# Gated cross-attention and FP4 feed-forward block: a looped schedule replaced by one written out, with 64-row score tiles and 32-column value tiles

## The chip, the cores and the metric

One core of one Trainium2 chip. The time is that of one execution on the device, in microseconds; the runs of the kernel before stand below. The engines are TensorE (PE), VectorE (DVE), ScalarE (ACT), GpSimd (POOL) and SyncE (SP, which issues most transfers here). Each takes its instructions in order and waits on semaphores.

## The reference

The input `x` has 2 x 1024 tokens of width 256, the context 2 x 77 tokens. With LN the layer norm without gain:

```
q  = LN(x) Wq + bq;   k, v = ctx Wk + bk, ctx Wv + bv         16 heads of 16
p  = softmax(q k^T / 4) over the 77 context tokens
x1 = x + tanh(g_xattn) * ((p v) Wo + bo)
y  = fp4(LN(x1))                    blocks of 16: scale = max|block| / 6,
                                    rounded to 0, .5, 1, 1.5, 2, 3, 4, 6
h  = silu(y fp4(Wg)^T) * (y fp4(Wu)^T)                        width 704
out = x1 + tanh(g_ffn) * (fp4(h) fp4(Wd)^T)
```

All in float32. Some products are done as sums of three single-pass products of rounded high parts and remainders (type fp32r); the others are float32 products, which PE runs as two passes, so that each shows as two matmuls in the trace.

## The kernel before

**Tiling.** The tokens make 16 tiles of 128 (`n`), and the two batches alternate. `p` is `n % 2`: nearly every buffer has two slots. For each tile, PE does this:

- `xn_T` turns the normalised tile (2 transposes), `q_proj` (L1710) projects it (4 products, 8 matmuls).
- `scores(n, p, g)` (L1641) makes the scores of four heads, `g` from 0 to 3, into PSUM bank `psS[g % 2]`: three fp32r matmuls with 128 rows (8 heads of 16) against a key matrix `kh`/`kl` that is zero outside of each head's own 16 rows. DVE takes the four maxima (`maxima`, L834), ACT four exponentials of 77 columns (`exps`, L407). The two banks alternate: group `g + 2` waits for the exponentials of group `g`.
- `probs_T` turns the 16 x 77 = 1232 probabilities of a token as ten chunks of 128 (10 transposes, in parts of 4, 4 and 2), ACT copies them into `pT`.
- `values` (L1680) multiplies each chunk, as the stationary operand, with a block of three heads' values and a column of ones for each (51 columns): 10 products, 20 matmuls. The ones give the sums of the exponentials. `att_norm` (DVE, L938) divides; `att_T` turns the result (2), `attention_out` (L1749) projects it (4 matmuls).
- DVE, POOL and ACT add the residual, normalise and quantise to FP4; `x_T` turns it (2), `gate_up` (L1660) does 18 fp32r matmuls into banks `psG`, ACT and DVE make `h`, DVE, POOL and ACT quantise it (`h_scale` to `h_quant`), `hidden_T` turns it (6) and `down_all` (L1782) multiplies (6 products, 12 matmuls) into `psO[1]`.

**What sets the order.** Each engine has its list written out by hand: `head()`, a loop `run(iteration, engine)` of 3 trips with two tiles each (L264; `FIRST_LOOP, TRIPS = 7, 3`), and `tail()`. In an iteration `i` PE does the scores of tile `i`, the attention of `i - 1`, gate and up of `i - 4` and down of `i - 5` (`LAG = 2`). The waits for a free PSUM bank follow from that pattern (`free`, L245). `done_apart` (L240) puts a one-column memset of `scratch` ahead of some DVE instructions.

Ahead of the tiles the weights are quantised on the chip, in five pieces (`weights_scale` to `weights_q`), turned by PE (`weights_T`, `weights_dT`), and the keys and values are prepared. SP stores each tile when `d_out` says that it is done (L334).

Of the kernel before, what the change touches and what calls it, by code (L numbers as in the profile page):

```python
# [27 lines left out]
SLOTS = 3  # L59
VW = HD + 1  # L60
# [8 lines left out]
XQ_AT = 7  # L69
LAG = 2  # L70
FIRST_LOOP, TRIPS = 7, 3


def head_base(c):

    return min(c * P // S, NH - SLOTS)


def constants():
    ident = np.eye(P, dtype=np.float32)  # L80
    row = np.arange(P)
    kmask = (row[:, None] // HD == np.arange(HPC)[None, :]).astype(np.float32)
    vmask = np.zeros((P, SC, SLOTS, VW), np.float32)
# [4 lines left out]
    return ident, kmask, vmask.reshape(P, SC * SLOTS * VW)  # L88


def build(nc, x, ctx, g_x, g_f, Wq, bq, Wk, bk, Wv, bv, Wo, bo, Wg, Wu, Wd, ident_c, kmask_c, vmask_c, out):
    with ExitStack() as st:
# [3 lines left out]
        def sem(name):  # L96
# [6 lines left out]
        vblk = sb("vblk", [P, B, SC, SLOTS * VW])  # L103
# [15 lines left out]
        scratch = sb("scratch", [P, 6])  # L119
        ctxs = sb("ctxs", [S, B, D])  # L120
        ctxT = sb("ctxT", [P, KC, B, S])
        rows = sb("rows", [S, SLOTS * S])
# [34 lines left out]
        att = sb("att", [P, 2, D])  # L157
# [5 lines left out]
        xn2 = sb("xn2", [P, D])  # L163
        xm = sb("xm", [P, XB])
        xs = sb("xs", [P, XB])
        xr = sb("xr", [P, XB])
        xa = sb("xa", [P, D])
        xc = sb("xc", [P, D], BF16)
        xneg = sb("xneg", [P, D])
# [6 lines left out]
        hm = sb("hm", [P, HB])  # L176
# [8 lines left out]
        psS = [st.enter_context(nc.psum_tensor(f"psS{b}", [P, 512], F32)) for b in range(2)]  # L185
# [28 lines left out]
        (b_pT, b_pTs, b_pv, b_rc, b_at, b_atT, b_atTs, b_wo, b_x1, b_st, b_mv, b_ve, b_rstd, b_xn, b_max,  # L214
         b_scale, b_inv, b_a, b_c, b_t, b_r, b_q) = [
            sem(n) for n in ("b_pT", "b_pTs", "b_pv", "b_rc", "b_at", "b_atT", "b_atTs", "b_wo", "b_x1",
# [5 lines left out]
        z_step = [sem(f"z_step{k}") for k in range(len(PARTS))]  # L222
        z_c, z_q, z_hT, z_hTs = [sem(n) for n in ("z_c", "z_q", "z_hT", "z_hTs")]
# [7 lines left out]
        def live(n):  # L231

            return not isinstance(n, int) or 0 <= n < TILES

        def done(eng, s, per, n, k=None):

            if not isinstance(n, int) or n >= 0:
                eng.wait_ge(s, per * n + (per if k is None else k))

        def done_apart(eng, s, per, n, col):  # L240

            done(eng, s, per, n)
            eng.memset(scratch[:, col:col + 1], 0.0)

        def free(eng, *readers):  # L245

            for s, per, n, k in readers:
                if live(n):
                    return done(eng, s, per, n, k)

        def just(i, k):

            return isinstance(i, int) and i == k

        def Xt(n):
            return X[:, n * D:(n + 1) * D] if isinstance(n, int) else X[:, bass.ds(n * D, D)]
# [6 lines left out]

        def run(iteration, eng):  # L264
# [5 lines left out]
        Z_BANKS = (psT[0], psT[1], psS[1])  # L270

        def hidden_banks(n):

            return (psS[1], psS[0]) if just(n, LAST - 2) or just(n, LAST - 1) else (psT[1], psT[0])
# [30 lines left out]
        def _(sp):  # L305
# [28 lines left out]
            def store(n, b):  # L334

                done(sp, d_out, 1, n)
                if isinstance(n, int):
                    dst = ov[:, n // 2, b, :]
                else:
                    dst = ov[:, bass.ds(n // 2, 1), b, :].rearrange("p t d -> p (t d)")  # L340
                sp.dma_start(dst, Xt(n)).then_inc(d_st, 16)

            def iteration(i, par):
                store(i - 6, par)

# [9 lines left out]
        def _(act):  # L355
# [13 lines left out]
            def values_out(b):  # L369

                act.wait_ge(s_v, B)
                act.activation(vs[:, b], psO[1][0:S, b * D:(b + 1) * D], ACT.Copy).then_inc(s_vs, 1)
# [18 lines left out]
            def weights_hi(t):  # L391
                k, lo, hi = W_BANKS[t]
                act.wait_ge(w_T, t + 1)
                for r0, r1, to in w_parts(lo, hi):
                    ins = act.activation(wgh[:, k, to:to + r1 - r0], psG[t % 2][:, r0 - lo:r1 - lo], ACT.Copy)
                ins.then_inc(w_hi, 1)

            def weights_down(t):
# [20 lines left out]
            def xn_out(n, p):  # L419
# [1664 lines left out]
```

## Time and profile before

| | |
|---|---|
| runs | 299.64, 299.47, 296.88 us; median 299.47 |
| profiled execution | span 297.4 us, 5649 instructions; the median of the runs is 2.1 us above this span |
| busy share of the span | PE 91%, weight loads 81%, DVE 84%, ACT 55%, POOL 44% |
| chain that ended last | PE 46%, DVE 16%, issue 16%, POOL 15%, DMA 2%, ACT 2% |
| memory traffic | 28 GB/s over the span |

The span runs from the first to the last instruction on the core. A busy time is the union of an engine's instructions; those of PE overlap, since matmuls are pipelined, and the end of one is modelled. "PEld" is PE loading the stationary operand. The chain of waits is followed back from the last instruction, at each step to what released it.

### The profile page before, as it was taken

The numbers are of one execution on the slowest core, as the hardware profiler recorded it, in microseconds if no ns is written. First come the engines' busy times: TensorE is split into PE (matmuls) and PEld (weight loads), VectorE is DVE, ScalarE is ACT, GpSimd is POOL, SyncE is SP. The second block draws the span as 40 slices with busy tenths as digits, with TensorE's granted clock in tenths as the row PEclk, the third lists the DMA queues.
The fourth block names the chain that finished last, engine by engine and source line by source line (L and its number), as shares of the span: only waits on it lengthen the run. The fifth ranks groups of instructions, "written<-read, shape, count | busy, mean of one in ns | idle before, by whom it ended". The sixth has DMA issues, their size and how long they took to land.

```text
span 297.4 us, 5649 instructions
## 1 busy us (share of the span) xinstructions
PE 271.2 (91%) x1634; PEld 239.6 (81%) x1634; DVE 249.3 (84%) x713; ACT 164.9 (55%) x534; POOL 132.3 (44%) x161
## 2 busy tenths in 40 slices
PE   3499996899999999999999999999999999859876
PEld 2349995899999898898989898988897998648654
DVE  1767759899999698787878787879999998999991
ACT  1145367689686547575757575655665664332321
POOL 0564527543438332354545444456444437433710
PEclk9999999899999999999999999999999999999979
DMA  4991000000000000000000000000000000000001
GB/s 100 320 367 48 1 1 0 2 0 2 2 1 2 18 2 18 3 19 0 18 0 18 0 18 0 18 0 20 1 20 1 18 2 19 0 18 2 18 18 35
DMA packets 9051, 8.54 MB, mean 29 GB/s; under 512 B 1580, under 2 KB 8775, under 8 KB 9031
## 3 DMA queue, kind: packets, MB, share of 16 engines
q1 hardware_dynamic: 7255, 7.50, 8.0%
q10 hardware_dynamic: 1776, 0.79, 1.0%
q8 instruction: 10, 0.16, 0.2%
q14 instruction: 10, 0.08, 0.1%
HBM read 6.19 MB, written 2.10 MB: 28 GB/s over the span
## 4 chain that ended last, share of the span: by engine, by line
PE 46%; DVE 16%; issue 16%; POOL 15%; DMA 2%; ACT 2%; SPq 0%; POOLq 0%; DVEq 0%; ACTq 0%
PE psO L1694 8%; PE psT L1700 8%; PE psO L1686 8%; POOL ha L1473 5%; POOL hq L1476 5%; PE psO L1717 4%; DVE ha L880 3%; PE psG L1609 3%; DMA X<-in_x 2%; PE psS L1652 2%; PE psG L1673 2%; PE psG L1677 2%; PE psG L1672 2%; PE psS L1655 2%; PE psS L1658 2%
## 5 line engine op out<-in xcount | busy, mean ns | idle before, releaser
L413 ACT ACTIVATE probs<-psS,negmax 128x77 f32<-128x77 f32 x256 | 60.5, 341 | 11.2 <-DVE negmax L836 11.2
L1694 PE MATMUL psO<-wdT,hT 128*128 128x256 f32 x192 | 46.5, 393 | 2.9 <-DVE X L884 2.2
L1694 PEld LDWEIGHTS psO<-wdT,hT 128*128 128x128 f32 x192 | 36.1, 196 | 9.7 <-DVE X L884 2.8
L1672 PE MATMUL psG<-wgh,xqh 128*128 128x512 f32 (+1 forms) x96 | 38.7, 404 | 4.2 <-DVE h L853 2.9
L1686 PE MATMUL psO<-vblk,pT 128*128 128x51 f32 x320 | 38.9, 274 | 0.5 <-DVE X L884 0.5
L1686 PEld LDWEIGHTS psO<-vblk,pT 128*128 128x128 f32 x320 | 38.4, 195 | 0.9 <-DVE X L884 0.9
L1473 POOL TENSOR_TENSOR ha<-hc,ha 128x704 f32<-128x704 bf16 x15 | 23.7, 1582 | 33.5 <-DVE ha L880 33.5
L1673 PE MATMUL psG<-wgl,xqh 128*128 128x512 f32 (+1 forms) x96 | 35.9, 374 | 0.0
L836 DVE TENSOR_REDUCE negmax<-psS 128x4 f32<-128x308 f32 x64 | 28.6, 469 | 6.8 <-PE psS L1658 6.5
L440 ACT ACTIVATE pT<-psT 128x512 f32<-128x512 f32 (+1 forms) x48 | 24.5, 526 | 16.7 <-PE psT L1700 16.3
L486 ACT ACTIVATE th<-psG 128x256 f32<-128x256 f32 (+1 forms) x48 | 17.5, 370 | 28.3 <-PE psG L1677 28.1
L1677 PE MATMUL psG<-wgh,xql 128*128 128x512 f32 (+1 forms) x96 | 28.4, 376 | 0.1
L1700 PE MATMUL psT<-ident,probs 128*128 128x128 f32 x160 | 25.1, 283 | 2.1 <-ACT probs L413 2.0
L1481 POOL TENSOR_TENSOR hr<-hr,below 128x44 f32<-128x44 f32 x15 | 3.9, 263 | 51.5 <-DVE hr L871 51.5
L844 DVE SCALAR_TENSOR_TENSOR tg<-th,psG 128x256 f32<-128x256 f32 (+1 forms) x48 | 18.5, 391 | 9.0 <-ACT th L486 8.9
L1442 POOL TENSOR_TENSOR ve<-mv,eps 128x1 f32<-128x1 f32 x32 | 7.8, 245 | 39.7 <-DVE mv L826 24.2
L1652 PE MATMUL psS<-kh,qh 128*128 128x308 f32 x64 | 25.4, 396 | 0.0
L1672 PEld LDWEIGHTS psG<-wgh,xqh 128*128 128x128 f32 x96 | 18.1, 188 | 7.6 <-ACT xqh L450 3.0
L1700 PEld LDWEIGHTS psT<-ident,probs 128*128 128x128 f32 x160 | 20.3, 147 | 4.0 <-ACT probs L413 2.9
L1476 POOL TENSOR_TENSOR hq<-ha,hs 128x704 f32<-128x704 f32 x15 | 20.9, 1396 | 1.7 <-POOL ha L1473 1.0
L1484 POOL TENSOR_TENSOR ha<-h,hr 128x704 f32<-128x704 f32 x15 | 21.0, 1402 | 1.4 <-POOL hr L1481 0.5
L1658 PE MATMUL psS<-kl,qh 128*128 128x308 f32 x64 | 20.7, 323 | 0.0
(117 smaller groups left out, 631.4 us busy)
## 6 DMA issues: line engine op xcount, KB each, us to landing
out_x<-X SPq DMA_DIRECT2D x16, 128.0 KB, 1.7
X<-in_x SPq DMA_DIRECT2D x2, 512.0 KB, 9.4
wraw<-in_L_ffn_w_down SPq DMA_DIRECT2D x1, 704.0 KB, 9.6
wraw<-in_L_ffn_w_gate ACTq DMA_DIRECT2D x1, 640.0 KB, 10.1
wraw<-in_L_ffn_w_up SPq DMA_DIRECT2D x1, 640.0 KB, 9.0
X<-in_x SPq DMA_DIRECT2D x4, 128.0 KB, 7.2
X<-in_x SPq DMA_DIRECT2D x2, 256.0 KB, 8.6
vblk<-in_vmask SPq DMA_DIRECT2D x2, 255.0 KB, 7.2
```

Source lines behind the costliest of these rows:

```text
L413: ins = act.activation(probs[:, p, hd * S:(hd + 1) * S], psS[g % 2][:, k * S:(k + 1) * S], ACT.Exp, bias=negmax[:, p, hd:hd + 1])
L836: dve.tensor_reduce(negmax[:, p, g * GH:(g + 1) * GH], psS[g % 2][:, 0:GW].rearrange("p (h s) -> p h s", s=S), AX.X, ALU.max, negate=True) ...
L1473: pool.tensor_tensor(ha[:, p], hc[:, p], ha[:, p], ALU.subtract).then_inc(d_r, 1)
L1476: pool.tensor_tensor(blocks(hq[:, p, 0:I]), blocks(ha[:, p]), per_block(hs[:, p], HB), ALU.mult).then_inc(d_q, 1)
L1652: pe.matmul(o, qh[:, p, k], hi, start=True, stop=False)
L1658: pe.matmul(o, qh[:, p, k], lo, start=False, stop=True).then_inc(s_sc, 1)
L1672: pe.matmul(o, xqh[:, p, k], wgh[:, k, at:at + w], start=(k == 0), stop=False)
L1673: pe.matmul(o, xqh[:, p, k], wgl[:, k, at:at + w], start=False, stop=False)
L1677: ins = pe.matmul(o, xql[:, p, k], wgh[:, k, at:at + w], start=False, stop=(k == KC - 1))
L1686: ins = pe.matmul(psO[1][:, at:at + SLOTS * VW], pT[:, p, c * P:(c + 1) * P], vblk[:, p, c, :], start=(c == 0), stop=(c == SC - 1), skip_g ...
L1694: return pe.matmul(psO[1][:, 0:D], hT[:, p, c * P:(c + 1) * P], wdT[:, c, :], start=(c == first), stop=(c == last))
L1700: ins = pe.transpose(o[:, k * P:(k + 1) * P], src[:, k * P:(k + 1) * P], ident[:, :])
```

## The change

1. The loop, the hand-written heads and tails, `just`, `free` and `done_apart` go. Every engine gets one straight list for all 16 tiles, in a new order; PE's list names, for each group of matmuls, the PSUM bank and the one semaphore value that frees it (`after`). A parameter `warm` could put matmuls of a zero tile in front; it is 0 in every call.
2. `scores(n, k)` does the eight heads of a half at once. Row half 0 (partitions 0 to 63, four heads) goes into bank 0, row half 1 into bank 1: 64-row matmuls of 308 columns, 6 in a half and 12 in a tile as before. `maxima` reads both banks in one instruction. Both banks are taken together, so half 1 waits for the exponentials of half 0, and half 0 for those of the tile before.
3. `values` is the other way round: the values of a pair of heads, 32 columns, are stationary, a chunk of 128 probabilities by 128 tokens streams. The result comes out turned, a pair of heads on 32 partitions. A chunk touches one pair or two: 17 products for 10, 34 matmuls for 20.
4. The sums of the exponentials come out of the exponentials (`accum_out`). DVE inverts them (`sum_inv`), POOL spreads each over its head's 16 columns (`sum_each`, new), PE turns that (`sums_T`, 2 transposes), ACT copies it (`sums_out`), and `att_norm` multiplies. `att_T` and `att_out` go.
5. The buffers of the normalisation and the FP4 steps of `x` get two slots. The last tile's finer steps (`last_*`) become `fine_*`.

```diff
-SLOTS = 3
-VW = HD + 1
+SLOTS = 4
+SHIFTS = 3
+PAIRW = 2 * HD
...
+def head_pairs(c):
+
+    return range(c * P // S // 2, min((c + 1) * P, NH * S) // S // 2 + 1) if c < SC - 1 else range(NH // 2 - 1, NH // 2)
...
-            with eng.Fori(0, TRIPS) as t:
-                iteration(2 * t + FIRST_LOOP, FIRST_LOOP % 2)
-                iteration(2 * t + FIRST_LOOP + 1, (FIRST_LOOP + 1) % 2)
...
-            def exps(n, p, g):
-                done(act, s_mx, NG, n, g + 1)
+            def exps(n, g):
+                p = n % 2
+                done(act, s_mx, 2, n, g // 2 + 1)
                 if g == 0:
                     done(act, b_pT, 3, n - 2)
+                    done(act, b_rc, 1, n - 2)
                 for k in range(GH):
                     hd = g * GH + k
-                    ins = act.activation(probs[:, p, hd * S:(hd + 1) * S], psS[g % 2][:, k * S:(k + 1) * S],
-                                         ACT.Exp, bias=negmax[:, p, hd:hd + 1])
-                    if hd == 8 * P // S:
+                    ins = act.activation(probs[:, p, hd * S:(hd + 1) * S], psS[:, g % 2, k * S:(k + 1) * S],
+                                         ACT.Exp, bias=negmax[:, p, hd:hd + 1], accum_out=rsum[:, p, hd:hd + 1])
+                    if hd in (4 * P // S, 8 * P // S):
                         ins.then_inc(s_px, 1)
                 ins.then_inc(s_ex, 1)
...
+            def maxima(n, k):
+                done(dve, s_sc, 4, n, 2 * k + 2)
+                dve.tensor_reduce(negmax[:, n % 2, 2 * k * GH:2 * (k + 1) * GH].rearrange("p (r h) -> p r h", r=2),
+                                  psS[:, :, 0:GW].rearrange("p r (h s) -> p r h s", s=S), AX.X, ALU.max,
+                                  negate=True).then_inc(s_mx, 1)
...
+            def att_norm(n, bank):
+
+                p = n % 2
+                done(dve, b_rcTs, 1, n)
+                done(dve, b_wo, 1, n - 2)
+                done(dve, b_pv, 1, n)
+                dve.tensor_tensor(attT[:, p], psO[bank][:, 0:KC * P], rinvT[:, p], ALU.mult).then_inc(b_at, 1)
...
+            def sum_each(n):
+
+                p = n % 2
+                done(pool, b_rcT, 1, n - 2)
+                done(pool, b_rc, 1, n)
+                pool.tensor_tensor(rinvE[:, p].rearrange("p (h d) -> p h d", d=HD),
+                                   rinv[:, p].unsqueeze(2).to_broadcast([P, NH, HD]),
+                                   one[:, :].unsqueeze(2).to_broadcast([P, NH, HD]), ALU.mult).then_inc(b_rcE, 1)
...
+            def ready(bank, after, warm):
+
+                if after is not None:
+                    pe.wait_ge(*after)
+                for _ in range(warm):
+                    pe.matmul(bank[:, 0:512], zero[:, 0:P], zero[:, :], start=True, stop=True)
...
+            def scores(n, k, warm=0):
+
+                p = n % 2
+                if k == 0:
+                    done(pe, s_ex, NG, n - 1)
+                else:
+                    done(pe, s_ex, NG, n, 2)
+                ready(psS[:, 0], None, warm)
+                if n < B and k == 0:
+                    pe.wait_ge(s_kh[p], 1)
+                    pe.wait_ge(s_kl, p + 1)
+                done(pe, q_hi, KC, n, k + 1)
+                done(pe, q_lo, KC, n, k + 1)
+                halves = [(psS[:, r, 0:GW], slice(r * P // 2, (r + 1) * P // 2), slice(r * GW, (r + 1) * GW)) for r in range(2)]
+                for o, rs, cs in halves:
+                    pe.matmul(o, qh[rs, p, k], kh[rs, p, k, cs], start=True, stop=False)
+                for o, rs, cs in halves:
+                    pe.matmul(o, ql[rs, p, k], kh[rs, p, k, cs], start=False, stop=False)
+                for o, rs, cs in halves:
+                    pe.matmul(o, qh[rs, p, k], kl[rs, p, k, cs], start=False, stop=True).then_inc(s_sc, 1)
...
+            def sums_T(n, bank, after=None, warm=0):
+                ready(psT[bank], after, warm)
+                done(pe, b_rcE, 1, n)
+                turn(psT[bank], rinvE[:, n % 2], KC).then_inc(b_rcT, 1)
+
+            VALUES = [(c, t) for c in range(SC) for t in head_pairs(c)]
+
+            def values(n, part, bank, after=None, warm=0):
+
+                p = n % 2
+                if part == 0:
+                    ready(psO[bank], after, warm)
+                    if n == 0:
+                        pe.wait_ge(s_vb, B)
+                for c, t in VALUES:
+                    if (c >= 6) != part:
+                        continue
+                    if (c, t) == VALUES[0] or c in (4, 8) and t == head_pairs(c)[0]:
+                        done(pe, b_pTs, 3, n, c // 4 + 1)
+                    j, at = t % 4, (2 * t - head_base(c)) * HD
+                    ins = pe.matmul(psO[bank][j * PAIRW:(j + 1) * PAIRW, t // 4 * P:(t // 4 + 1) * P],
+                                    vblk[:, p, c, at:at + PAIRW], pT[:, p, c * P:(c + 1) * P],
+                                    start=(t // 4 == 0 and c == 2 * t * S // P),
+                                    stop=(c == min((2 * t + 2) * S - 1, NH * S - 1) // P), skip_group_check=True)
+                if part == 1:
+                    ins.then_inc(b_pv, 1)
...
+            scores(9, 0)
+            probs_T(8, 0, 1, after=(q_xnTs, 11))
+            down(2, 1, 1)
+            probs_T(8, 1, 0, after=(c_lo, 6))
+            q_proj(10, 0, after=(b_x1, 8))
+            gate_up(5, 1, 1, after=(c_h, 15))
+            probs_T(8, 2, 1, after=(b_pTs, 25))
+            sums_T(8, 0, after=(b_pTs, 26))
+            scores(9, 1)
+            values(8, 0, 1, after=(d_out, 3))
+            values(8, 1, 1)
+            x_T(6, 1, after=(b_pTs, 27))
+            gate_up(5, 2, 0, after=(c_h, 16))
+            attention_out(8, 0, after=(q_lo, 22))
...
+            scores(15, 1)
+            gate_up(12, 0, 1, after=(c_h, 35))
```

After that last score group PE's list still has gate and up of tiles 12 to 15, the second part of down of tile 7 and all of 8 to 15. In the list before, down of tiles 10 to 15 follows the last score matmul (L2013).

## Rows read from the trace of the kernel before

**Rows 1.** The page's part 1: busy us, share of the span, instructions.

```profile
PE 271.2 (91%) x1634; PEld 239.6 (81%) x1634; DVE 249.3 (84%) x713; ACT 164.9 (55%) x534; POOL 132.3 (44%) x161
```

**Rows 2.** Windows: busy us (count) of PE, PEld, DVE, ACT, POOL; clock, DMA share, GB/s.

```profile
0.00:15.00 15.00, 5.88 (x22) 4.66 (x22) 7.37 (x20) 2.38 (x5) 4.83 (x13) 1.00 0.77 212
15.00:60.00 45.00, 41.14 (x212) 36.33 (x213) 34.44 (x81) 25.59 (x86) 23.61 (x23) 0.96 0.20 68
60.00:255.00 195.00, 192.33 (x1261) 173.94 (x1259) 172.75 (x530) 125.04 (x416) 89.43 (x112) 1.00 0.03 8
255.00:297.40 42.40, 31.82 (x144) 24.67 (x142) 34.78 (x85) 11.93 (x29) 14.47 (x14) 0.96 0.05 16
```

**Rows 3.** Timeline of PE in the loop: start, us, instruction, count, idle before.

```profile
126.28 0.39 PE L1652 MATMUL psS<-kh,qh 128*128 128x308 f32 x1
...
126.65 0.30 PE L1658 MATMUL psS<-kl,qh 128*128 128x308 f32 x1
126.79 0.30 PE L1652 MATMUL psS<-kh,qh 128*128 128x308 f32 x1
...
127.43 1.06 PE L1717 MATMUL psO<-xnT,wq 128*128 128x128 f32 x8
128.32 1.66 PE L1686 MATMUL psO<-vblk,pT 128*128 128x51 f32 x14
129.92 0.44 PE L1700 MATMUL psT<-ident,xq 128*128 128x128 f32 x2
...
131.52 0.39 PE L1673 MATMUL psG<-wgl,xqh 128*128 128x512 f32 x1
131.75 0.39 PE L1672 MATMUL psG<-wgh,xqh 128*128 128x512 f32 x1
...
136.34 0.44 PE L1700 MATMUL psT<-ident,hq 128*128 128x128 f32 x2 [0.18 <-POOL hq L1476]
...
137.65 0.60 PE L1700 MATMUL psT<-ident,hq 128*128 128x128 f32 x4
138.09 2.84 PE L1694 MATMUL psO<-wdT,hT 128*128 128x256 f32 x12
140.77 0.38 PE L1700 MATMUL psT<-ident,xn 128*128 128x128 f32 x2
...
141.34 0.39 PE L1652 MATMUL psS<-kh,qh 128*128 128x308 f32 x1
```

**Rows 4.** Groups by form, weight loads of L1638: busy us, mean ns, idle.

```profile
L1638 PEld LDWEIGHTS psG<-ident,wraw 128*128 128x128 f32 x10 | 1.2, 147 | 0.0
...
L1638 PEld LDWEIGHTS psG<-ident,wraw 128*64 128x64 f32 x2 | 0.2, 111 | 0.0
```

**Rows 5.** Timeline of PE, 15 to 20 us.

```profile
16.05 1.91 PE L1599 MATMUL psO<-wv,ctxT 128*77 128x256 f32 x4
17.89 1.13 PE L1600 MATMUL psO<-bvr,ones 1*77 1x256 f32 x2
18.95 1.56 PE L1599 MATMUL psO<-wv,ctxT 128*77 128x256 f32 x3
```

**Rows 6.** Timeline of PE in the tail.

```profile
286.72 4.43 PE L1694 MATMUL psO<-wdT,hT 128*128 128x256 f32 x12 [2.22 <-DVE X L884]
```

**Rows 7.** The page's part 5: busy us, mean ns, idle before, releaser.

```profile
L836 DVE TENSOR_REDUCE negmax<-psS 128x4 f32<-128x308 f32 x64 | 28.6, 469 | 6.8 <-PE psS L1658 6.5
...
L1481 POOL TENSOR_TENSOR hr<-hr,below 128x44 f32<-128x44 f32 x15 | 3.9, 263 | 51.5 <-DVE hr L871 51.5
```

**Rows 8.** Groups by form, POOL's bias add.

```profile
L1490 POOL TENSOR_TENSOR X<-X,gbo 128x256 f32<-128x256 f32 x10 | 8.4, 862 | 6.3 <-DVE xn L831 6.3
```

**Rows 9.** Groups by form, ACT: the exponentials and the shortest activation.

```profile
L413 ACT ACTIVATE probs<-psS,negmax 128x77 f32<-128x77 f32 x256 | 60.5, 341 | 11.2 <-DVE negmax L836 11.2
...
L367 ACT ACTIVATE tg<-gates 128x2 f32<-128x2 f32 x1 | 0.2, 203 | 4.7 <-DMA gates<-in_g_ffn 4.7
```

**Rows 10.** Timeline of ACT in the loop: one burst of exponentials.

```profile
130.76 0.96 ACT L413 ACTIVATE probs<-psS,negmax 128x77 f32<-128x77 f32 x4
```

More of the change, by code:

```diff
@@ L435, in probs_out @@
                 a, m = [(0, 4), (4, 4), (8, 2)][part]
-                bank = psT[1] if part == 2 else psT[0]
                 done(act, b_pT, 3, n, part + 1)
@@ new lines, in tanh @@
+            def tanh(n, j, bank):
+                done(act, c_gu, NJ, n, j + 1)
+                act.activation(th[:, bank, 0:JS[j]], psG[bank][:, 0:JS[j]], ACT.Tanh, scale=0.5).then_inc(c_th, 1)
+            keys(1)
+            gate_tanh()
+            xn_out(0, 0)
+            q_rounded(0, 0)
+            xn_out(1, 1)
+            exps(0, 0)
+            weights_c(0)
+            exps(0, 1)
+            q_rounded(1, 1)
+            values_out(0, 0)
+            values_out(1, 0)
+            probs_out(0, 0, 0)
@@ L1574, in context_T, with turn @@
+            def turn(o, src, m):
+                for k in range(m):
+                    ins = pe.transpose(o[:, k * P:(k + 1) * P], src[:, k * P:(k + 1) * P], ident[:, :])
+                return ins
+            def context_T(bank, after=None, warm=0):
+                pe.wait_ge(s_zero, 1)
+                ready(psT[bank], after, warm)
                 pe.wait_ge(l_ctx, 16)
@@ new lines, in q_proj @@
+            def q_proj(n, bank, after=None, warm=0):
+                ready(psO[bank], after, warm)
+                if n == 0:
+                    pe.wait_ge(l_wq, 16)
+                done(pe, q_xnTs, 1, n)
+                for m in range(KC):
+                    for k in range(KC):
+                        ins = pe.matmul(psO[bank][:, m * P:(m + 1) * P], wq[:, k, m * P:(m + 1) * P],
+                                        xnT[:, n % 2, k * P:(k + 1) * P], start=(k == 0), stop=(k == KC - 1))
+                ins.then_inc(q_q, 1)
@@ new lines, in attention_out, with x_T @@
+            def attention_out(n, bank, after=None, warm=0):
+                ready(psO[bank], after, warm)
+                if n == 0:
+                    pe.wait_ge(l_wo, 16)
+                done(pe, b_at, 1, n)
+                for k in range(KC):
+                    ins = pe.matmul(psO[bank][:, 0:D], attT[:, n % 2, k * P:(k + 1) * P], wo[:, k, :], start=(k == 0),
+                                    stop=(k == KC - 1))
+                ins.then_inc(b_wo, 1)
+            def x_T(n, bank, after=None, warm=0):
+                ready(psT[bank], after, warm)
+                done(pe, b_q, 1, n)
+                turn(psT[bank], xq[:, n % 2], KC).then_inc(c_xT, 1)
@@ L2061, in _, with hidden_T, down @@
-            head()
-            run(iteration, pe)
-            tail()
+            def hidden_T(n, part, bank, after=None, warm=0):
+                ready(psT[bank], after, warm)
+                done(pe, d_q, 1, n)
+                a, m = [(4, 2), (0, 4)][part]
+                turn(psT[bank], hq[:, n % 2, a * P:(a + m) * P], m).then_inc(d_hT, 1)
+            DOWN = [*range(4, HC), *range(4)]
+            def down(n, part, bank, after=None, warm=0):
+                if part == 0:
+                    ready(psO[bank], after, warm)
+                    if n == 0:
+                        pe.wait_ge(w_ds, HC // 2)
+                done(pe, d_hTs, 2, n, part + 1)
+                for c in DOWN[0:2] if part == 0 else DOWN[2:]:
+                    ins = pe.matmul(psO[bank][:, 0:D], hT[:, n % 2, c * P:(c + 1) * P], wdT[:, c, :], start=(c == DOWN[0]),
+                                    stop=(c == DOWN[-1]))
+                if part == 1:
+                    ins.then_inc(d_dn, 1)
@@ new lines, in fine_T, with fine_down @@
+            def fine_T(n, j, bank, after=None, warm=0):
+                ready(psT[bank], after, warm)
+                done_fine(pe, z_q, n, j)
+                chunks = PARTS[j][2]
+                turn(psT[bank], hq[:, n % 2, chunks[0] * P:], len(chunks)).then_inc(z_hT, 1)
+            def fine_down(n, j, bank, after=None, warm=0):
+                if j == 0:
+                    ready(psO[bank], after, warm)
+                done_fine(pe, z_hTs, n, j)
+                for c in PARTS[j][2]:
+                    ins = pe.matmul(psO[bank][:, 0:D], hT[:, n % 2, c * P:(c + 1) * P], wdT[:, c, :], start=(c == 0),
+                                    stop=(c == HC - 1))
+                if j == NJ - 1:
+                    ins.then_inc(d_dn, 1)
@@ new lines, in _ @@
+            down(1, 1, 1)
+            sums_T(7, 1, after=(b_pTs, 23))
+            gate_up(4, 0, 1, after=(c_h, 11))
+            probs_T(7, 2, 1, after=(b_rcTs, 8))
+            values(7, 0, 0, after=(d_out, 1))
+            scores(8, 1)
+            values(7, 1, 0)
+            gate_up(4, 1, 0, after=(c_h, 12))
+            hidden_T(2, 0, 0, after=(c_lo, 5))
+            q_proj(9, 1, after=(d_out, 2))
+            hidden_T(2, 1, 1, after=(b_pTs, 24))
+            gate_up(4, 2, 1, after=(c_h, 13))
```

2991 lines of the change are left out of this document (1624 added, 1367 removed).

## The prediction

> **What bounds the kernel now.** I read the page's busy times first. TensorE (PE) is busy 91% of the span, VectorE (DVE) 84%, ScalarE (ACT) 55%, GpSimd (POOL) 44% [rows 1]. A share says little where stages differ, so next comes the busy time by stage [rows 2]. From 60 to 255 us PE is busy 192.33 of 195 us; before 15 us it waits for inputs, and behind 255 us it is busy only 31.82 of 42.4 us, with DVE the fuller engine at 34.78.
>
> A modelled end makes a busy PE no proof, so I then took the listing of one token tile's matmuls and read starts, not durations [rows 3]. From one tile's first score matmul to the next one's is 141.34 - 126.28 = 15.06 us. Start to start, a 308-column score matmul takes 0.14 (126.65 to 126.79), a query projection 0.11 (0.89 for 8), a value matmul 0.114 (1.60 for 14), a gate/up matmul of 512 columns 0.23 (one of 384 by its length 0.17), a down matmul of 256 columns 0.223 (2.68 for 12), a transpose 0.11 (0.44 for 4). Per tile that is: scores 12 x 0.14 = 1.68, values 20 x 0.114 = 2.28, projection 0.89, gate/up 12 x 0.23 + 6 x 0.17 = 3.78, down 2.68, output projection 4 x 0.22 = 0.88, transposes 22 x 0.11 = 2.42; in all 14.61 of 15.06. PE issues back to back, and the 0.45 left are waits such as the 0.18 for `hq`. So in this stage only fewer or shorter PE turns count.
>
> Note the value matmul: it streams 51 columns, yet takes the 0.11 of a 128-column one: its load of 128 stationary columns sets the turn, not its stream.
>
> **Scores, 64-row tiles.** The count stays 12 a tile, as six pairs on separate row halves and PSUM banks. No row shows two matmuls side by side. A pair costs 0.28 if one goes after the other, as now; 0.14 if the halves run together; 0.22 if two loads of 128 columns, 0.11 each, must follow one another. I take 0.15, near the stream, since the halves share neither rows nor bank: 6 x 0.15 = 0.90, saving 0.78. Ends: 0 and 0.84; a loss is excluded, since in sequence they cost what they cost now.
>
> **Values, 32-column tiles.** Ten chunks of 128 keys meet 17 (chunk, head pair) products, in two passes each as now: 34 matmuls for 20. Each streams 128 columns, so alone it takes the turn of a projection (0.111; with the old 0.114 in view I use 0.112). The short load no longer sets the turn: one of 64 columns lasts 111 ns where one of 128 lasts 147 [rows 4]. Upper end 34 x 0.112 = 3.81 a tile, 1.53 more than now. Lower end: four column tiles fully together, where the busiest tile has five of the 17 products, 10 x 0.112 = 1.12, saving 1.16. I take two side by side on average, 34 x 0.056 = 1.90, saving 0.38; this is the term I know least.
>
> **Going into and out of a tile shape.** The rows have one case: two matmuls with a single row among full ones [rows 5]. 16.05 to 17.89 holds four of 256 columns, 17.89 to 18.95 the two one-row ones. Spaced at 0.43, twice the 0.22 of the same width in [rows 3], so at the lower clock level, 1.2 GHz (though 0.96 is on record for that stage [rows 2]), they would need 1.72 and 0.86; the visit costs 0.12 + 0.20 = 0.32. Each tile now makes four visits, two of scores and two of values: 0.64 if the cost follows the clock, 1.28 if not, 0 at the least. I take 0.64. The Trainium skill's "TensorEngine Tiling (Array Packing)", Key Properties, says that changing the tiling mode drains the engine, which speaks against this change. The one-row visit agrees; on the skill's word alone, which gives no price, the term could not be set.
>
> **Sum for PE**: -0.78 - 0.38 + 0.64 = -0.52 a tile, x 16 = -8.3 us.
>
> **The order written out.** (a) The loop's 0.45 of waits a tile, over the 13 tiles or so of the middle stage, is 6 us; an order with no repeated pattern can put other matmuls there. I take half, -3; bounds 0 and -6. (b) After the last score matmul the old order has six tiles' down products left, the new one eight and a half, so PE has more to put into the 10.6 idle us of the tail [rows 2]. There twelve down matmuls took 4.43 us against 2.84 in the loop, that is at the lower clock level [rows 3, 6]. I take -4; bounds +3 (the zero tiles are absent, PE may sit at the lower level longer) and -8. (c) Longer code: the page shows no wait for it in the head, which is straight code too; 0.
>
> **What lies beside PE.** DVE: 64 reductions of 469 ns become 32 over two banks, between 15 and 30 us against 30 [rows 7], and the small spacing memsets go; a gain hidden behind PE. POOL: 16 new spreads of the reciprocal sums, priced as the bias add of the same 128x256, 0.862, 14 us [rows 8]. It had 51.5 us of idle before `hr` alone [rows 7], and each spread runs while the last quarter of the probabilities is turned and copied; uncovered it would delay the attention product, not PE's other work. ACT: 256 exponentials now also sum. No row shows that; between nothing and one more shortest activation, 0.203 [rows 9], so 0 to 52 us on 165. I take 0.1 each, 26 us: ACT reaches 191, still loose. The output transposes turn into transposes of the sums, two for two. SP's stores keep their order and their one wait.
>
> **Total**: -8.3 - 3 - 4 = -15.3. Against the profiled execution's span of 297.4 that is 282.1; the median of the runs, 299.47, stands 2.1 above the span, so **284 us**.
>
> **Rivals.** *R1, all four column tiles run at once.* -0.84 - 1.16 + 0.64 = -1.36 a tile, -22 in all, with the -7 of the order 270 us. For it: tiles share no stationary columns. Against: matmuls of the same tile follow one another in the list.
>
> *R2, starts stay in program order.* The code names a head pair's products next to one another: the column tile goes 0 0 1 1 2 2 3 3 0 0 0 1 1 2 2 3 3, each twice for the passes. If no matmul starts before the one ahead has started, only the first of a new tile joins its forerunner: 34 less 7 joins leave 27 turns x 0.112 = 3.02, 0.74 more than now. -0.78 + 0.74 + 0.64 = +0.60 a tile, +9.6, less 7: 302 us. For it: in [rows 3] every start follows its forerunner's. The Trainium skill's "TensorE: Matmul & The Clock Gate", Part 3, states that matmuls start and end in program order; by that rule 302 it is, and no run here shows tiles yet.
>
> *R3, slower: value tiles do not overlap at all* (or the 64 rows and 32 columns are tiles in name only). Place: the value block of each tile; price 34 x 0.112 - 2.28 = +1.53, with nothing gained on scores and no change of shape +24.5, less 7: 317 us. It decides once a value matmul's turn passes (2.28 + 0.78 - 0.64 + 7/16)/34 = 0.084 us; R2 stands at 0.089, my forecast at 0.056. Against it: separate output partitions and stationary columns.
>
> *R4, slower: one score buffer.* Both banks now fill together, so the next half's scores wait for eight exponentials, and PE takes its matmuls in order: behind a late score everything on PE stands, and DVE and ACT after it. Half a tile: three pairs and the fill, about 0.75, a reduction of at most 0.94, eight exponentials at 0.21 (0.96 for four, less one's 0.341, over three [rows 10]) plus up to 0.2, so 1.7 to 3.3: 3.4 to 5 us before hand-overs. PE has half of 14.1, 7 us, of other work to cover that. It decides past 7; at 8 us a half it costs 1.9 a tile, 30 in all, 314 us.
>
> **Chances.** Forecast 0.38, R1 0.26, R2 0.17, R3 0.12, R4 0.07. About 1% (3 us) is what a measurement can tell here. Faster: 0.36 + 0.26 + 0.03 = 0.65. Within 1%: 0.02 of the forecast and 0.08 of R2, 0.10. Slower: 0.06 + 0.12 + 0.07 = 0.25. The range takes in the forecast, R1 and R2 with the order's bounds: 264 to 306; the forecast's own is 274 to 294.
>
> **What would show it.** Score pairs starting under 0.02 apart and 0.14 to 0.16 pair to pair; the mean turn of a value matmul near 0.056 (0.033 is R1, 0.089 R2, 0.112 R3); 0.16 lost per visit of a tile shape; the reductions never behind a wait of microseconds for PE (else R4); PE's idle behind the last score matmul below 8 us. I am wrong if value turns pass 0.084, if a visit costs 0.3 or more, or if the scheduled order leaves PE idle in the middle.

## The result, and the profile after

The changed kernel takes **276.41 us** (median of 4 runs, 276.05 to 282.29) against 298.87 in the same session: ratio 0.9258, 95% interval 0.9216 to 0.9301. The forecast was 284, range 264 to 306. The profiled execution has a span of 274.2 us against 297.4. Executions of one kernel differ by up to some 7 us (the kernel before: 292.55 to 299.64 over all sessions), so experiments are compared by their medians and, finer, by stretches of their traces. Of the traces with 128-column value matmuls and with products in turn (spans 289.8 and 278.5 us), only what comes after tile 8's first score matmul is used for a price.

The page's part 1 (busy us, share of the span, instructions), which answers [rows 1]:

```profile
PE 250.4 (91%) x1858; PEld 203.0 (74%) x1858; DVE 242.6 (88%) x636; ACT 183.8 (67%) x790; POOL 140.4 (51%) x178
```

PE has 224 matmuls more (16 x 14 value matmuls) and 20.8 us less to do. ACT has 256 instructions more. The shares would have told none of it: PE stands at 91% in both.

The windows, which answer [rows 2] (columns as there):

```profile
0.00:15.00 15.00, 5.22 (x21) 4.33 (x21) 6.52 (x18) 4.39 (x11) 3.69 (x13) 1.00 0.80 230
15.00:60.00 45.00, 38.56 (x265) 30.20 (x264) 38.85 (x81) 31.07 (x147) 28.28 (x33) 0.85 0.19 65
60.00:240.00 180.00, 175.93 (x1420) 143.12 (x1419) 169.96 (x470) 137.04 (x606) 92.56 (x120) 1.00 0.03 8
240.00:274.20 34.20, 30.66 (x157) 25.35 (x155) 27.28 (x70) 11.28 (x28) 15.87 (x15) 1.00 0.08 28
```

Three things are to be seen. The middle is still bound by PE: 4.1 us idle in 180. The tail (here from 240 us, before from 255) has 3.5 idle us in place of 10.6. And in the stage from 15 to 60 us part of PE's work runs at the lower of its two clock levels: the granted clock on record is 0.85. The 0.96 on record for the kernel before must not be read as a faster head, as five microseconds of both show, before first (columns as above):

```profile
35.00:40.00 5.00, 5.00 (x24) 5.00 (x24) 3.65 (x7) 1.81 (x3) 3.58 (x4) 1.00 0.00 2
```

```profile
35.00:40.00 5.00, 5.00 (x24) 4.67 (x25) 2.83 (x7) 2.80 (x16) 2.24 (x3) 0.50 0.00 0
```

Both start 24 matmuls there, one with 1.00 on record and one with 0.50. By spacing both are at the lower level: eight projection matmuls take 1.71 us from start to start (38.13 to 39.84 before, 37.31 to 39.02 after), where the loop before took 0.89 [rows 3]. So the kernel before, too, ran its head at the lower level, up to about 42 us, although the record doesn't say so.

One tile's matmuls on PE (start, us, instruction, count), which answer [rows 3]:

```profile
121.69 0.62 PE L2084 MATMUL psG<-wgh,xql 128*128 128x512 f32 x2
122.15 0.38 PE L1906 MATMUL psT<-ident,probs 128*128 128x128 f32 x2
122.46 1.06 PE L2048 MATMUL psO<-pT,vblk 128*32 128x128 f32 x20
123.45 0.41 PE L2012 MATMUL psS<-kh,qh 64*128 64x308 f32 x2
123.69 0.30 PE L2014 MATMUL psS<-kh,ql 64*128 64x308 f32 x2
123.84 0.30 PE L2016 MATMUL psS<-kl,qh 64*128 64x308 f32 x2
124.07 0.66 PE L2048 MATMUL psO<-pT,vblk 128*32 128x128 f32 x14
124.65 0.50 PE L2079 MATMUL psG<-wgh,xqh 128*128 128x512 f32 x1
```

Start to start, two score matmuls take 0.14 to 0.15 (123.69 to 123.84), as one did in [rows 3]; in the trace the two of a pair start 0.005 or less apart here, and at most 0.010 apart in the whole middle. The 34 value matmuls take 0.99 + 0.58 = 1.57 us, 0.046 each with the way out included, where 14 of the old ones took 1.60. By single starts the 20 go off in four groups of four, 0.013 apart inside a group and 0.109 from group to group, and then four singly, 0.109 apart; the 14 in groups of 4, 4, 3 and 3. Eight and four turns of 0.109 are 1.31 us a tile. The 2 x 0.13 that are left are mostly the ways out: the last matmul of a block is followed after 0.20 (0.202 in the trace) where 0.11 is usual, and into a block it is the same (122.15 plus 0.11, then 122.46).

The groups that answer [rows 7 to 10] (busy us, mean ns | idle before and its releaser):

```profile
L363 ACT ACTIVATE probs<-psS,negmax 128x77 f32<-128x77 f32 x256 | 80.2, 355 | 9.1 <-DVE negmax L874 8.9
L363 ACT ACTIVATION_READ_ACCUMULATOR probs<-psS,negmax 128x1 f32 x256 | 59.9, 236 | 0.0
L874 DVE TENSOR_REDUCE negmax<-psS 128x8 f32<-128x616 f32 x32 | 25.3, 790 | 4.8 <-PE psS L2016 4.8
L1723 POOL TENSOR_TENSOR rinvE<-rinv,one 128x256 f32<-128x256 f32 x16 | 9.9, 621 | 6.0 <-DVE rinv L882 6.0
```

The wide reductions wait 4.8 us for PE in all and the exponentials 9.1 for them, where 11.2 stood in [rows 9]. With PE idle for 4.1 us of the middle, the single score buffer is no bottleneck. The spreads on POOL took 0.62 each, not 0.86. The sums of ACT show as an instruction of their own.

The tail's down matmuls on PE, which answer [rows 6]:

```profile
259.38 0.66 PE L1906 MATMUL psT<-ident,hq 128*128 128x128 f32 x4 [0.23 <-ACT hT L418]
259.87 4.48 PE L2104 MATMUL psO<-wdT,hT 128*128 128x256 f32 x20
264.19 0.82 PE L1906 MATMUL psT<-ident,hq 128*128 128x128 f32 x6
265.56 0.41 PE L1906 MATMUL psT<-ident,hq 128*128 128x128 f32 x2 [0.55 <-DVE hq L1064]
```

Twenty in 4.32 us, 0.216 each: full speed, where twelve took 4.43.

### The profile page after: what moved, and what is told of

It reads as the page before. It is cut to its first block, busy times and chain, and to the rows that moved or that the text cites. A ratio compares the mean times of both kernels' runs of the same rounds, so it can differ in the third digit from the quotient of the medians.

```text
span 274.2 us, 6094 instructions
## 1 busy us (share of the span) xinstructions
PE 250.4 (91%) x1858; PEld 203.0 (74%) x1858; DVE 242.6 (88%) x636; ACT 183.8 (67%) x790; POOL 140.4 (51%) x178
## 4 chain that ended last, share of the span: by engine, by line
PE 59%; DVE 26%; POOL 6%; issue 5%; DMA 2%; ACT 1%; SPq 0%; DVEq 0%; POOLq 0%
PE psT L1906 11%; PE psO L2104 8%; PE psO L2048 7%; PE psG L2079 6%; PE psG L2080 5%; PE psG L2084 5%; PE psO L2061 4%; PE psO L1993 4%; PE psS L2012 3%; DVE xn L861 2%; DVE negmax L874 2%; DMA wk<-in_L_xattn_Wk 2%; POOL rstd L1682 2%; PE psS L2016 1%; DVE xn L919 1%
## 5 line engine op out<-in xcount | busy, mean ns | idle before, releaser
L363 ACT ACTIVATE probs<-psS,negmax 128x77 f32<-128x77 f32 x256 | 80.2, 355 | 9.1 <-DVE negmax L874 8.9
L363 ACT ACTIVATION_READ_ACCUMULATOR probs<-psS,negmax 128x1 f32 x256 | 59.9, 236 | 0.0
L2104 PE MATMUL psO<-wdT,hT 128*128 128x256 f32 x180 | 43.7, 380 | 0.0
L2104 PEld LDWEIGHTS psO<-wdT,hT 128*128 128x128 f32 x180 | 32.4, 190 | 4.0 <-issue 0.4
L874 DVE TENSOR_REDUCE negmax<-psS 128x8 f32<-128x616 f32 x32 | 25.3, 790 | 4.8 <-PE psS L2016 4.8
L2048 PE MATMUL psO<-pT,vblk 128*32 128x128 f32 x544 | 26.1, 279 | 0.0
L2048 PEld LDWEIGHTS psO<-pT,vblk 128*32 128x32 f32 x544 | 18.6, 109 | 5.4 <-issue 5.2
L1993 PE MATMUL psO<-xnT,wq 128*128 128x128 f32 x128 | 21.0, 317 | 1.0 <-ACT xnT L372 1.0
L1753 POOL TENSOR_TENSOR hq<-ha,hs 128x704 f32<-128x704 f32 x15 | 20.9, 1394 | 1.2
L1682 POOL TENSOR_TENSOR rstd<-ve,mhalf 128x1 f32<-128x1 f32 x32 | 18.9, 591 | 4.6 <-POOL ve L1675 0.4
L1993 PEld LDWEIGHTS psO<-xnT,wq 128*128 128x128 f32 x128 | 19.0, 226 | 2.8 <-issue 1.5
```

The lines of the kernel that those rows point to most:

```text
L363: ins = act.activation(probs[:, p, hd * S:(hd + 1) * S], psS[:, g % 2, k * S:(k + 1) * S], ACT.Exp, bias=negmax[:, p, hd:hd + 1], accum_ou ...
L874: dve.tensor_reduce(negmax[:, n % 2, 2 * k * GH:2 * (k + 1) * GH].rearrange("p (r h) -> p r h", r=2), psS[:, :, 0:GW].rearrange("p r (h s) ...
L1682: pool.tensor_tensor(out_[:, p:p + 1], ve[:, p:p + 1], mhalf[:, :], ALU.pow).then_inc(s_out, 1)
L1993: ins = pe.matmul(psO[bank][:, m * P:(m + 1) * P], wq[:, k, m * P:(m + 1) * P], xnT[:, n % 2, k * P:(k + 1) * P], start=(k == 0), stop=(k ...
L2048: ins = pe.matmul(psO[bank][j * PAIRW:(j + 1) * PAIRW, t // 4 * P:(t // 4 + 1) * P], vblk[:, p, c, at:at + PAIRW], pT[:, p, c * P:(c + 1) ...
L2104: ins = pe.matmul(psO[bank][:, 0:D], hT[:, n % 2, c * P:(c + 1) * P], wdT[:, c, :], start=(c == DOWN[0]), stop=(c == DOWN[-1]))
```

## The experiments

Ratios are to the kernel before in the same session. For the traces one table carries most: when the first score matmul of tiles 0, 8 and 15 starts, and the stretches between. The head stage lies in the first stretch, the second (seven tiles) is at full clock in every kernel. Products in turn show why the second is the one to read prices from: there the first stretch is 4.6 longer than the changed kernel's, with a head at the lower level up to 45 us, and the second is the same.

```
kernel                     first  tile 8  tile 15  span  | 0 to 8  8 to 15  15 to end
before                      21.9   126.3   232.8  297.4  |  104.3   106.5    64.6
before, 64-row scores       20.7   126.5   234.9  299.2  |  105.8   108.4    64.3
new order, both undone      18.9   118.4   219.5  283.8  |   99.5   101.1    64.3
new, values undone          18.1   125.1   225.7  289.8  |  107.0   100.6    64.1
new, scores undone          17.5   113.9   210.6  274.0  |   96.4    96.6    63.5
new (after)                 18.3   116.4   211.1  274.2  |   98.1    94.8    63.1
new, no sums                17.8   116.4   211.0  273.6  |   98.5    94.6    62.6
new, one column tile        18.0   133.8   244.0  312.2  |  115.8   110.2    68.2
new, in turn                18.0   120.7   215.5  278.5  |  102.7    94.7    63.1
new, warmed head            18.3   113.5   208.3  271.4  |   95.3    94.8    63.1
warmed, scores undone       18.1   114.3   211.0  274.6  |   96.3    96.6    63.6
warmed, more zero tiles     18.1   114.2   209.0  272.1  |   96.2    94.8    63.1
```

**Scores undone** (the changed kernel with scores over 128 rows):

```
-  halves = [(psS[:, r, 0:GW], slice(r * P // 2, (r + 1) * P // 2), ...
+  halves = [(psS[:, r, 0:GW], slice(0, P), ...
```

> The changed kernel with its scores as full 128-row matmuls again (the same 12 a tile, the key matrix is zero elsewhere, so the result is the same), all else and the order kept. Theory A, PE's turns set the pace: a tile's scores take 12 x 0.141 + 0.10 = 1.79 us where the listing of the changed kernel shows 2 x 0.62 = 1.24, so +0.55 a tile, 6 to 9 us in all, 282 to 286. Theory B, the order gave the gain and PE has slack behind DVE (94% busy in the middle): 0 to +2 us.

Measured 276.24 us, ratio 0.9401 (0.9301 to 0.9502): no change against 276.41. The trace says why this isn't the price of the tiles: from tile 8 to 15 it lost 1.9 us, 0.27 a tile, and in the stretch before it won 1.6, with a head that stayed at the upper level from 24 us on (149 matmuls from 20 to 40 us for the 97 of the changed kernel). A block of six, among matmuls of 128 rows and columns, takes 0.93 with 0.03 ahead of it; as three pairs 0.62 with 0.20 ahead of it. So 0.14 a block, 0.27 to 0.28 a tile, is what the pairs are worth, and of the 0.42 a block that the streams save, 0.28 goes into the visit.

**Values undone**, and **both undone** (22 matmuls with 128 stationary columns in place of 34 with 32):

```
-  VALUES = [(c, t) for c in range(SC) for t in head_pairs(c)]
+  VALUES = [(c, h) for c in range(SC) for h in sorted({t // 4 for t in head_pairs(c)})]
...
-  pe.matmul(psO[bank][j * PAIRW:(j + 1) * PAIRW, ...], vblk[:, p, c, at:at + PAIRW], pT[...], ...)
+  pe.matmul(psO[bank][:, t * P:(t + 1) * P], vblk[:, p, c0:c0 + 2]..., pT[...], ...)
```

> The changed kernel with 128-column value tiles: for each chunk and each half of the heads one product with 128 stationary columns (11 products, 22 matmuls for 34), no column tile and no change of tile shape. The columns are those of two chunks side by side, so the attention is not the reference's; shapes, waits and order are. Theory A: 22 x 0.112 = 2.46 us a tile where the changed kernel shows about 1.31 of turns and 0.36 of shape changes, +0.8 a tile, 8 to 13 us in all, 284 to 290. Theory B: 0 to +3 us.

> Both undone together (scores as in e1, values as in e2; the attention is not the reference's): what is left is the new order. Theory A: the two add up, +15 to +22 us, 291 to 298, so the order alone is worth 1 to 8 us against the kernel before. Theory B: below 282.

Values undone: 288.86 us (286.09 to 291.58); the ratio, 0.9735 (0.9545 to 0.9925), goes by the two runs at 286. Both undone: 284.73, ratio 0.9693 (0.9591 to 0.9796). PE's value matmuls with 128 columns (start, us, instruction, count):

```profile
131.10 1.73 PE L2048 MATMUL psO<-pT,vblk 128*128 128x128 f32 x14
132.76 0.41 PE L2012 MATMUL psS<-kh,qh 64*128 64x308 f32 x2
133.01 0.30 PE L2014 MATMUL psS<-kh,ql 64*128 64x308 f32 x2
133.15 0.30 PE L2016 MATMUL psS<-kl,qh 64*128 64x308 f32 x2
133.38 1.16 PE L2048 MATMUL psO<-pT,vblk 128*128 128x128 f32 x8
```

Fourteen in 1.66 where the twenty narrow ones take 0.99. From tile 8 to 15 the 32-column tiles are worth 5.8 us, 0.83 a tile (100.6 to 94.8), or 0.64 with scores of 128 rows (101.1 to 96.6). The two parts don't add up exactly; both together are 6.4, 0.91 a tile. The order alone is worth 13.6 us of span in the profiled executions, and 9 (3.1%) by the ratio. The 13.6 are (from times before rounding) 3.1 ahead of the first score matmul, 4.9 up to tile 8, 5.4 up to tile 15 and 0.3 behind it. The 4.9 are not the order's work alone: from 20 to 40 us PE starts 86 matmuls in the kernel before, at the lower level, and 121 with both undone.

**No sums** (the sums of the exponentials are left out on ACT, a constant takes their place):

```
-  ACT.Exp, bias=negmax[...], accum_out=rsum[:, p, hd:hd + 1])
+  ACT.Exp, bias=negmax[...])
```

> The changed kernel with the sums of the exponentials left out of the exponentials (the sums are a constant, the attention is not the reference's): 256 accumulator readings go, 59.9 us of ACT's 183.8. If ACT and the one score buffer are loose, as forecast: -2 to +1 us. Rival R4, the score buffer's cycle holds PE: each half is shorter by eight readings, more than 1 us, and -8 us or more shows.

Measured 274.79, ratio 0.9337 (0.9206 to 0.9469): 1.6 us less than the changed kernel, inside the -2 to +1 of a loose ACT, and from tile 8 to 15 94.6 against 94.8. ACT's row:

```profile
L363 ACT ACTIVATE probs<-psS,negmax 128x77 f32<-128x77 f32 x256 | 60.5, 348 | 13.3 <-DVE negmax L875 13.0
```

ACT is busy 162.9 us in place of 183.8, so the sums cost it 20.9, and PE's middle is no shorter without them. A single score buffer behind a slow ACT (R4) is out.

**One column tile** (all value products in columns 0 to 31):

```
-  ins = pe.matmul(psO[bank][j * PAIRW:(j + 1) * PAIRW, ...
+  ins = pe.matmul(psO[bank][0:PAIRW, ...
```

> The changed kernel with all 34 value matmuls in the first column tile, one after the other on the same 32 partitions (the attention is not the reference's). If the four column tiles run at once now, 12 turns of 0.109 become 34: +2.4 us a tile, +22 to +38 us in all, 298 to 314, which is the price of R3. If the tiles did not overlap in the changed kernel (the starts in its listing being modelled), no change.

Measured 313.81, ratio 1.0563 (1.0471 to 1.0654), 37 us more than the changed kernel. On PE:

```profile
133.78 0.41 PE L2012 MATMUL psS<-kh,qh 64*128 64x308 f32 x2
134.03 0.31 PE L2014 MATMUL psS<-kh,ql 64*128 64x308 f32 x2
134.17 0.30 PE L2016 MATMUL psS<-kl,qh 64*128 64x308 f32 x2
139.85 2.37 PE L2048 MATMUL psO<-pT,vblk 128*32 128x128 f32 x20
```

The block of 20 takes 2.30 with its way out, that of 14 1.65: a turn of 0.109 for each. With 3.95 a tile in place of 1.57, 16 tiles are 38 us. In the trace the loss from tile 8 to 15 is 15.4 us, 2.2 a tile, so most of the 37 is this; the head, at the lower level in this execution up to 45 us, also differs. This is R3's case for the values, and the overlap of the column tiles is what it lacks.

**In turn** (the same products listed in turn over the column tiles, 0 1 2 3 0 1 2 3, where the change lists two products of a tile side by side; a product's two passes stay next to each other in both, and here each block waits for its probabilities once, at its head):

```
+  rank[c, t] = (c >= 6, seen.get(key, 0), t % 4)
+  VALUES = sorted(VALUES, key=lambda ct: rank[ct])
```

> The changed kernel with the value products listed in turn over the four column tiles (0 1 2 3 0 1 2 3 instead of 0 0 1 1 2 2 3 3), so that neighbours in the list are of different tiles; the result is the same. If a tile's matmuls overtake those of another that stand ahead of them in the list, the order in the list is of no matter: within 2 us of 276. If starts keep the list's order (R2), the changed kernel pays 27 turns and this one some 18: -0.9 us a tile, -8 us or more.

Measured 276.12, ratio 0.928 (0.9216 to 0.9343): the same as 276.41. The two blocks of a tile:

```profile
126.80 1.06 PE L2054 MATMUL psO<-pT,vblk 128*32 128x128 f32 x20
127.79 0.41 PE L2012 MATMUL psS<-kh,qh 64*128 64x308 f32 x2
128.04 0.30 PE L2014 MATMUL psS<-kh,ql 64*128 64x308 f32 x2
128.18 0.30 PE L2016 MATMUL psS<-kl,qh 64*128 64x308 f32 x2
128.41 0.64 PE L2054 MATMUL psO<-pT,vblk 128*32 128x128 f32 x14
```

0.99 for the 20, as with neighbours of the same tile. So the order of the list doesn't set the time of the block; eight turns of the column tile with the most products do.

**64-row scores in the old order** (the kernel before with this part alone):

```
+  rs = slice((g % 2) * P // 2, (g % 2 + 1) * P // 2)
...
-  pe.matmul(o, qh[:, p, k], hi, start=True, stop=False)
+  pe.matmul(o, qh[rs, p, k], hi, start=True, stop=False)
...
```

> The kernel before with one part of the change alone: each group's scores as 64-row matmuls on its own half of the rows (same result), loop and order as they were. Each of three visits a tile costs about 0.18 for the shape, 0.54; only the two groups that stand next to each other can overlap, 3 x 0.14 = 0.42: +0.1 a tile, -2 to +3 us against before. If 64 rows by themselves halved the scores' 1.68 us, -10 us.

Measured 301.66, ratio 1.0147 (1.0077 to 1.0217): some 4 us slower, more than the +3 allowed for. The profiled executions differ by 1.8: 3.3 lost between the first score matmul and tile 15, 1.2 won ahead of it and 0.3 behind. One tile on PE:

```profile
126.49 0.41 PE L1653 MATMUL psS<-kh,qh 64*128 64x308 f32 x2
126.74 0.31 PE L1656 MATMUL psS<-kh,ql 64*128 64x308 f32 x2
126.88 0.31 PE L1659 MATMUL psS<-kl,qh 64*128 64x308 f32 x2
127.12 0.44 PE L1701 MATMUL psT<-ident,probs 128*128 128x128 f32 x2
...
130.94 0.41 PE L1653 MATMUL psS<-kh,qh 64*128 64x308 f32 x1
131.18 0.30 PE L1656 MATMUL psS<-kh,ql 64*128 64x308 f32 x1
131.32 0.29 PE L1659 MATMUL psS<-kl,qh 64*128 64x308 f32 x1
131.55 0.50 PE L1673 MATMUL psG<-wgh,xqh 128*128 128x512 f32 x1
```

The loop often sets only one of a pair at a time (x1, not x2). From 60 us on 22 blocks stand alone so, and each costs 0.28 more than with 128 rows, since it pays the visit and has no partner; the 14 paired ones gain 0.13 each, in all some 4 us of loss. So this part is a loss without the order written out, which puts both halves together, and a small gain with it.

**Warmed head** (zero-tile matmuls, through the kernel's own parameter, in six waits of the first 30 us: 6, 10, 2, 8, 2 and 3):

```
-  xn_T(0, 0, after=(s_cTs, 1))
+  xn_T(0, 0, after=(s_cTs, 1), warm=10)
...
-  scores(0, 0)
+  scores(0, 0, warm=8)
```

> The changed kernel with matmuls of the zero tile put into six waits of the head (6 before the context transposes, 10 before the first tile's, 2, 8, 2 and 3 before its projection, first scores, the second projection and the second part of the probabilities); the result is the same. If the clock level in the head (0.85 granted from 15 to 60 us in the changed kernel, 1.00 with e1, whose seventh tile started 2.9 us earlier) holds the start back: -2 to -4 us. If DVE and the loads set the head's pace: -1 to +1 us.

Measured **272.55** (272.12 to 273.23), ratio 0.9169 (0.9107 to 0.9231): 3.9 us less than the changed kernel, and the fastest version here. The same work on PE, first in the changed kernel, then with the warmed head:

```profile
31.50 0.62 PE L2012 MATMUL psS<-kh,qh 64*128 64x308 f32 x2
...
32.56 3.67 PE L1954 MATMUL psG<-vs,rows 77*128 77x64 f32 x16
36.03 1.06 PE L1954 MATMUL psO<-vs,rows 77*128 77x64 f32 x4
...
37.31 1.91 PE L1993 MATMUL psO<-xnT,wq 128*128 128x128 f32 x8
```

```profile
29.25 0.81 PE L1901 MATMUL psT<-zero 128*128 128x512 bf16 x3
29.90 0.63 PE L1906 MATMUL psT<-ident,probs 128*128 128x128 f32 x4
30.49 0.41 PE L2012 MATMUL psS<-kh,qh 64*128 64x308 f32 x2
...
31.11 2.00 PE L1954 MATMUL psG<-vs,rows 77*128 77x64 f32 x16
32.95 0.61 PE L1954 MATMUL psO<-vs,rows 77*128 77x64 f32 x4
...
34.07 1.16 PE L1993 MATMUL psO<-xnT,wq 128*128 128x128 f32 x8 [0.29 <-DVE vblk L797]
```

3.67 us for sixteen matmuls is the lower level, 1.2 GHz; 2.00 is 2.4 GHz. In the changed kernel the level fell after PE had waited 0.46 us from 30.38; with zero tiles in this wait it stayed up. The wait by itself doesn't decide it: with scores over 128 rows and no zero tiles PE waited 0.56 us for the same transposes, up to 30.15, and the level stayed up there too. Between 20 and 23 us the warmed kernel's matmuls are at the lower level like the changed kernel's. In the windows from 15 to 60 us the clock on record is 0.92 in place of 0.85.

**Warmed head, scores undone; and more zero tiles** (21 more, between 42 and 60 us):

```
-  attention_out(1, 1, after=(b_at, 2))
+  attention_out(1, 1, after=(b_at, 2), warm=8)
```

> The changed kernel with the zero-tile matmuls of the warmed head and with scores of 128 rows; nothing else differs from the warmed kernel at 272.55 us. Theory A (the 64-row pairs are worth 0.14 a block, 0.27 a tile, and the equal totals of the changed kernel and the 128-row one came from their heads, one with low clock between 31 and 42 us, the other at full clock): with heads alike, 16 x 0.27 = 4.3 us more, 276 to 278. Theory B (the 64-row pairs are worth nothing in the total, other work fills what they free): 272 to 273.5.

> The warmed kernel with 21 more zero-tile matmuls of 512 columns, set into the waits that it still has between 43 and 63 us (two before the first attention product, four before the weight transposes of tile 2, one before the values of tile 1, three before a quarter of the probabilities of tile 2, eight before the second attention product, three before the weight transposes of tile 3). Theory A (low clock in the head still costs: 2.9 us of matmuls between 54.4 and 58 us run at twice their usual spacing): 1 to 2 us less than the warmed kernel, 270.5 to 271.5. Theory B (the head is by now bound by VectorE and ScalarE, and what the clock gives back turns into waits for them): 272 to 273. Theory C (zero tiles stand in the way of late work): 273 to 275.

Scores undone: 276.28 (275.53 to 279.22), ratio 0.9404 (0.934 to 0.9468): 3.7 us more than the warmed kernel, against 4.3 expected. With like heads the 64-row pairs show their worth. More zero tiles: 273.89 (272.7 to 276.21), ratio 0.9315 (0.9253 to 0.9377), 1.3 more than the warmed kernel (0.7 between the profiled executions), as theory C has it. PE there:

```profile
54.43 1.90 PE L1901 MATMUL psO<-zero 128*128 128x512 bf16 x8 [1.87 <-DVE attT L890]
56.17 1.03 PE L2061 MATMUL psO<-wo,attT 128*128 128x256 f32 x4
```

The eight stand behind the wait that they were to fill, and start only when `attT` is there; they hold up the product by 1.74 us. The same product took 2.04 in the warmed kernel, at the lower level from 54.43 on: one loss in place of the other.

## Why the prediction was right, and where it was not

**The bound.** Right for the middle: PE's starts set the time there, and nothing that DVE, ACT or POOL took on came to the surface. The reductions came out inside their 15 to 30 us (25.3), the spreads below their 14 (9.9), ACT at 183.8 where 191 stood.

**Scores.** The pair is right: 0.15 forecast, 0.14 found, against 0.22 for two loads in sequence. The net gain is smaller, 0.27 a tile where 0.78 less two visits of 0.16 is 0.46, because a visit of 64 rows costs 0.28.

**Values.** Here the step failed, to the good side. I took two side by side, 1.90 us a tile; all four run together, 1.31 us of turns. That is R1's mechanism, and R1's 1.12 is missed only because the products come in two blocks, in which the busiest column tile has 8 and 4 of the 34. By the 2.28 that the prediction counts for the old matmuls the turns save 0.97 in place of 0.38. With the two ways in and out (1.57 + 2 x 0.09 = 1.75, less 1.31: 0.22 a visit) 0.53 is left, 0.06 was forecast.

My argument against R1, that matmuls of one tile follow one another in the list, is refuted: four start within 0.04 us, while two of one tile start 0.109 apart (one column tile), so matmuls listed later must have overtaken. (The rows don't name a matmul's column tile; the overtaking follows from these two spacings.) So it doesn't hold for PE's matmuls in different column tiles that each engine takes its instructions in order, as the section on the chip has it. The Trainium skill's "TensorE: Matmul & The Clock Gate", Part 3, has matmuls keep program order; R2, worked out from it, is 302 us, and the traces of both lists differ from it.

**Visits.** 0.16 was forecast; 0.28 (scores) and 0.22 (values) came, about 1.0 a tile in place of 0.64. That lies between the two readings of the one-row row among [rows 5]: 0.64 if the cost follows the clock, 1.28 if not. The Trainium skill's "TensorEngine Tiling (Array Packing)", Key Properties, says that a change of mode drains the engine; the 0.20 into and out of each value block agrees.

**The sum for PE**: forecast -0.52 a tile; by blocks -0.27 - 0.53 = -0.80; between both undone, which has 22 matmuls of 0.111 for the old 20, and the changed kernel, -0.91. Over 16 tiles that is -13 in place of -8.3.

**The order.** -7 was forecast, 9 to 14 came. Of its parts, (a) failed: PE's idle time in the middle did not go, 2.67 of 195 us before, 4.1 of 180 after; and the 6 us that it started from were more than the 2.67 that [rows 2] has for the whole middle. (b) came at its far end, -8: 7.1 us of idle in the tail and 1.6 of low clock. It held for the reason given: after the last score matmul PE has 96 down matmuls left in place of 72. (That is eight tiles, not eight and a half: the second part of down of tile 7 stands ahead of `scores(15, 1)`.) Not foreseen: the first score matmul comes 3 to 4 us earlier, and both halves of a tile's scores stand together. What each is worth in the 13.6 was not taken apart, and some of the 13.6 is the level of the two heads. (c) was not tested by itself.

**What was left out.** Parts and order add up to -13 - 13.6, or some 27 us, and 23.2 came. (With the 9 of the ratio for the order the sum is 22; the shortfall rests on the profiled executions, by the stretches that follow.) The rest went to a place that no step had: the head. Between tiles 0 and 8 the changed kernel won 1.4 us over both undone, between tiles 8 and 15 6.4. In the head its level fell at 31 us and the work up to 42 us ran at twice the spacing; with both undone the level stayed up there. The warmed head wins 2.8 of it back in that stretch. That the shorter blocks made the level fall is not shown: the version with scores over 128 rows, whose value blocks are as short, kept the upper level there. So the forecast's 8 us of error has two gains that I had too small, and one loss that I had not seen.

**Luck.** The total is nearer than its terms. Over 16 tiles the turns of the values gave 9 us more than forecast and the visits took 6 us more; the order gave 2 to 7 us more, and the low level in the head cost some 3 (the 2.8 of the warmed head). The range, 264 to 306, also holds R1 and R2, so that the result lies in it says little for two tiles side by side, and the traces speak against it.

**The rivals.** R1's mechanism is the true one, its 270 was not reached. R2 falls with the list in turn, R3 with one column tile (313.8; the 317 also had no gain on the scores and no visits), R4 without the sums.

## What to carry to other kernels

Count the turns of the busiest column tile, not of the list, and charge each stay in another tile shape some 0.2 to 0.3 us, as found here: a stay pays only if it holds several matmuls that can run side by side, so first put the partners next to each other, then cut them into tiles. When PE's work gets shorter in a stage where others are late, look at the clock level there, by the spacing of equal matmuls and not by the granted clock on record alone; zero tiles helped here only where they stood ahead of the wait. And when an undone part changes nothing in the total, compare a stretch in the middle before calling it worthless: the heads may differ.

## What the hardware showed that was not expected

Matmuls in different column tiles overtake one another in the list: 0.99 us for the block of 20 in either order, in groups of four starts 0.007 to 0.013 apart. Two on the halves of the rows mostly start 0.003 to 0.005 apart.

Summing along with an exponential is a second instruction, ACTIVATION_READ_ACCUMULATOR, 236 ns each in the row; it overlaps the next exponential, so 256 of them added 20.9 us to ACT's busy time and not 59.9.

A kernel with less work for PE ran with a lower clock: 0.85 from 15 to 60 us, against 1.00 in its version with scores over 128 rows, and the totals came out equal. And the granted clock on record can miss a low stretch: 24 matmuls in five microseconds at 0.50 and at 1.00, with the same spacing.
